# Two images side by side in TensorE for the MLP of a windowed-attention block

## The edit

The `hid` buffer gets twice its size, two buffers of two images. The loops of TensorE and ScalarE go by strips. fc1 reads only the 64 rows of its image, weights and data, and writes to banks 4 and 5 for even strips, 0 and 1 for odd ones. fc2 of both images of a strip is issued back to back, once both Gelus are done.

```diff
-        hid = sb("hid", [128, 2, SC])
+        hid = sb("hid", [128, 2, 2, SC])
...
 # ScalarE
-                for u in range(UNITS):
-                    act.wait_ge(s_f1, pr * UNITS + u + 1)
-                    if u >= 2:
-                        act.wait_ge(s_f2, pr * UNITS + u - 1)
-                    nc.scalar.activation(hid[:, u % 2, :], ps[:, 4 + u % 2, 0:SC], ACT.Gelu, bias=vec[:, FB1:FB1 + 1]).then_inc(s_g, 1)
+                for s in range(STRIPS):
+                    for i in range(2):
+                        act.wait_ge(s_f1, pr * UNITS + 2 * s + i + 1)
+                        if s >= 2:
+                            act.wait_ge(s_f2, pr * UNITS + 2 * s - 2)
+                        nc.scalar.activation(hid[:, s % 2, i, :], ps[:, (0 if s % 2 else 4) + i, 0:SC], ACT.Gelu,
+                                             bias=vec[:, FB1:FB1 + 1]).then_inc(s_g, 1)
...
 # TensorE
-                for u in range(UNITS + 1):
-                    n1 = pr * UNITS + u
-                    if u < UNITS:
-                        s = u // 2
+                def hidden_bank(s, i):
+
+                    return (0 if s % 2 else 4) + i
+
+                for s in range(STRIPS + 1):
+                    if s < STRIPS:
                         pe.wait_ge(s_xm, pr * STRIPS + s + 1)
-                        if u >= 2:
-                            pe.wait_ge(s_g, n1 - 1)
-                        mm(ps[:, 4 + u % 2, 0:SC], wfc1[:, u % 2, :], xc[:, s * SC:s * SC + SC], start=True, stop=True).then_inc(s_f1, 1)
-                    if u >= 1:
-                        s, i = (u - 1) // 2, (u - 1) % 2
-                        pe.wait_ge(s_g, n1)
                         if s >= 2:
-                            pe.wait_ge(s_x3, pr * STRIPS + s - 1)
-                        mm(ps[C * i:C * i + C, 6 + s % 2, 0:SC], wfc2[:, :], hid[:, (u - 1) % 2, :], start=True, stop=True).then_inc(s_f2, 1)
+                            pe.wait_ge(s_g, pr * UNITS + 2 * s - 2)
+                        for i in range(2):
+                            r = slice(C * i, C * i + C)
+                            mm(ps[:, hidden_bank(s, i), 0:SC], wfc1[r, i, :], xc[r, s * SC:s * SC + SC], start=True, stop=True).then_inc(s_f1, 1)
+                    if s >= 1:
+                        pe.wait_ge(s_g, pr * UNITS + 2 * s)
+                        if s >= 3:
+                            pe.wait_ge(s_x3, pr * STRIPS + s - 2)
+                        for i in range(2):
+                            mm(ps[C * i:C * i + C, 6 + (s - 1) % 2, 0:SC], wfc2[:, :], hid[:, (s - 1) % 2, i, :], start=True, stop=True).then_inc(s_f2, 1)
```

## The program it belongs to

```python
# block 0: windows of 7x7, 4 heads, DIM = 64
xw2 = xw + attention(layernorm(xw)) @ proj_w + proj_b
xn2 = _layernorm(xw2, ln2_g, ln2_b)
mlp = gelu(xn2 @ fc1_w + fc1_b, approximate=False) @ fc2_w + fc2_b   # 64 -> 128 -> 64
xw3 = xw2 + mlp
# block 1: low = 2x2 mean, high = x - upsampled low; 1x1 convolutions, batch norm, PReLU
# block 2: channel gate, top 38 of 64, drops a box about each maximum
# block 3: attention over all 3136 positions of an image, 8 query/key channels, residual
```

## Where the time went without the edit

| | |
|---|---|
| median of the runs | 8955.06 us |
| the profiled execution: its time | 8959.69 us |
| the profiled execution: its span | 8957.9 us |
| mean granted TensorE clock | 0.927 |
| TensorE (PE) busy | 7989.9 us, 89% |
| VectorE (DVE) busy | 5768.0 us, 64% |
| ScalarE (ACT) busy | 4812.0 us, 54% |
| GpSimd (POOL) busy | 3931.4 us, 44% |
| chain that ended last, by engine | PE 67%, DVE 15%, ACT 7%, issue 6%, POOL 5% |

### Its profile

The page is one execution under the profiler, slowest core; times in us unless marked ns, Lnnn a source line. Parts: engine busy times, 40 slices in busy tenths (PEclk is TensorE's granted clock), DMA queues, the critical chain, the costliest instruction groups (busy, mean ns, idle before and its releaser), DMA issues.

```text
span 8957.9 us, 241760 instructions
## 1 busy us (share of the span) xinstructions
PE 7989.9 (89%) x105962; PEld 4081.8 (46%) x105962; DVE 5768.0 (64%) x10040; ACT 4812.0 (54%) x9108; POOL 3931.4 (44%) x2309
## 2 busy tenths in 40 slices
PE   5898988979889898998979989799897998979989
PEld 3344444445444354453544535445354453544534
DVE  3665757667576675766757667575665756657566
ACT  3464554545545455564555646555465554655645
POOL 1352544526345263452634526254362543625436
PEclk9898998989989899998998989899898998989989
DMA  0000000000000000000000000000000000000000
GB/s 13 9 9 8 2 9 9 9 8 2 16 2 9 8 2 16 2 9 8 2 16 2 9 8 2 16 2 9 8 2 16 2 9 8 2 16 2 9 1 9
DMA packets 14556, 67.84 MB, mean 8 GB/s; under 512 B 8672, under 2 KB 9408, under 8 KB 9408
## 3 DMA queue, kind: packets, MB, share of 16 engines
q1 hardware_dynamic: 13504, 52.37, 1.6%
HBM read 26.67 MB, written 25.69 MB: 6 GB/s over the span
## 4 chain that ended last, share of the span: by engine, by line
PE 67%; DVE 15%; ACT 7%; issue 6%; POOL 5%; SPq 1%; POOLq 0%; DMA 0%; ACTq 0%; DVEq 0%
PE ps L893 20%; PE ps L860 12%; PE ps L882 10%; PE ps L904 5%; DVE nm L1239 4%; POOL psum L415 3%; DVE nmax L1063 3%; PE ps L789 2%; PE ps L783 2%; DVE ex L1072 2%; PE ps L821 2%; ACT vh L484 2%; PE ps L685 1%; PE ps L666 1%; PE ps L841 1%
## 5 line engine op out<-in xcount | busy, mean ns | idle before, releaser
L1239 DVE TENSOR_REDUCE nm<-ps 128x1 f32<-128x448 f32 x5600 | 3326.8, 621 | 1238.7 <-PE ps L860 1215.6
L415 POOL TENSOR_TENSOR psum<-p 128x896 f32<-128x896 f32 x1344 | 2825.0, 2102 | 2396.3 <-ACT p L602 2396.3
L602 ACT ACTIVATE p<-ps 128x448 f32<-128x448 f32 (+1 forms) x5600 | 2734.6, 541 | 1888.3 <-PE ps L882 1830.5
L893 PE MATMUL ps<-p,vt 128*32 128x448 f32 x22400 | 2749.3, 543 | 7.6 <-ACT acc L609 6.0
L860 PE MATMUL ps<-kst,qst 96*32 96x448 bf16 x21952 | 2289.1, 379 | 108.5 <-DVE nm L1239 107.8
L882 PE MATMUL ps<-qst,kst 99*32 99x448 bf16 x21952 | 1718.8, 356 | 13.2 <-ACT qst L590 13.2
L860 PEld LDWEIGHTS ps<-kst,qst 96*32 96x32 bf16 x21952 | 699.6, 96 | 1244.0 <-DVE nm L1239 536.8
L882 PEld LDWEIGHTS ps<-qst,kst 99*32 99x32 bf16 x21952 | 717.5, 97 | 671.9 <-issue 197.2
L893 PEld LDWEIGHTS ps<-p,vt 128*32 128x32 f32 x22400 | 751.8, 111 | 465.8 <-ACT p L602 118.2
L904 PE MATMUL ps<-psum,ones 128*32 128x224 f32 x10752 | 824.0, 353 | 14.1 <-POOL psum L420 14.1
L378 POOL TENSOR_TENSOR ex<-ex,rden 128x784 f32<-128x784 f32 x256 | 383.3, 1519 | 913.8 <-DVE rden L1085 913.8
(11 more groups left out here) (188 smaller groups left out, 8356.2 us busy)
## 6 DMA issues: line engine op xcount, KB each, us to landing
x<-in_x SPq DMA_DIRECT2D x16, 1568.0 KB, 6.5
out<-y SPq DMA_DIRECT2D x16, 1568.0 KB, 5.1
vec<-in_qkv_b SPq DMA_DIRECT2D x24, 0.1 KB, 1.5
sel<-in_sel SPq DMA_DIRECT2D x1, 144.0 KB, 2.4
spread<-in_spread SPq DMA_DIRECT2D x1, 128.0 KB, 2.4
wproj<-in_proj_w SPq DMA_DIRECT2D x8, 4.0 KB, 1.6
wfc<-in_fc_w SPq DMA_DIRECT2D x3, 32.0 KB, 2.1
wqk<-in_WqT SPq DMA_DIRECT2D x6, 2.0 KB, 1.9
```

The lines of the kernel that those rows point to most:

```text
L415: nc.gpsimd.tensor_tensor(psum2[:, kk % RS, :, :], p[:, 2 * kk % RING, :, :], p[:, (2 * kk + 1) % RING, :, :], ALU.add).then_inc(s_p2s, 1)
L602: nc.scalar.activation(p[0:m, t % RING, i, :], ps[0:m, score_bank(b, t, i), 0:BQ], ACT.Exp).then_inc(s_p, 1)
L893: last = mm(ps[r:r + 32, 4, 0:BQ], vt[:, t, r:r + 32], p[:, t % RING, r // C, :], start=t == 0, stop=t == TILES - 1)
L1239: v.tensor_reduce(nm2[0:m, g, i, e:e + 1], ps[0:m, chunk_bank("chunk", n), 0:EC], X_AXIS, ALU.max).then_inc(s_m, 1)
```

## On the chip

New time over old: 0.9857, so faster.

| | before | after |
|---|---|---|
| median | 8962.76 us (4 runs, 8954.16 to 8977.19) | 8834.49 us (4 runs, 8823.75 to 8851.85) |
| ratio | | 0.9857, 95% interval 0.9833 to 0.9881 |
| the profiled execution: time, span | 8959.69, 8957.9 us | 8826.38, 8824.6 us |
| mean granted TensorE clock | 0.927 | 0.920 |

What follows compares the result with a forecast made beforehand. TensorE bounds the MLP; with matmuls side by side VectorE sets the pace. Saving 13.6 us for each of 16 pairs, 218 us, less about 20 us for first strips and slower clock, gives 8760 us, range 8705 to 8845 us.

Steps and rivals of the forecast that it cites:

- TensorE bounds the stage, and two matmuls will lie side by side: MLP, first Gelu to last residual add: paired fc1 and fc2 matmuls overlap, a strip costs TensorE 1.66 us, not 3.32.
- Then VectorE sets the pace, 3.63 us for two strips: MLP after the change: VectorE's residual adds and high-pass subtraction take 3.63 us for two strips and limit the stage.
- the length of the MLP stage before and after, with the allowance for it: MLP's last add at 228.3 us, not 241.90: 13.6 us for each of 16 pairs, less about 20 us.
- The first residual add: MLP start: the first add can start near 216.8 us, two Gelus and 0.80 us after the first Gelu at 214.78.
- The strongest way to slower: Stretch from 300 to 350 us at clock 0.50: 30 us more costs about 15 us a pair, near 8980 us; slower 0.03.

## Review

### Why the prediction came out too fast

**The main cause of the outcome.** The MLP went from 26.44 to 16.65 us a pair, 157 us in all, because neighbouring matmuls now lie side by side in TensorE's array. The parts were taken one by one: with the new buffers and waits but nothing side by side the stage took 25.2 us, with fc2 alone side by side 17.8 us, with fc1 too 16.65 us (15.8 us in pairs with only a short slow-clock stretch). So the buffers are worth 1.2 us, fc2's overlap 7.5 us and fc1's 1.1 us. Two things keep the second overlap small. VectorE takes over: with fc1 side by side in all strips but the first, and the clock up, the stage took 15.0 us, 2.8 us under 17.8. And side by side in the first strip too, it came with a slow clock in all 16 pairs, which took 1.7 us of the 2.8 back. The energy pass of block 3 and block 1 gave 26 us back, and the profile's span fell by 133 us, the median by 128 us (8962.76 to 8834.49).

**TensorE bounds the stage, and two matmuls will lie side by side: right.** The prediction said 1.66 us a strip in place of 3.32 us, from score matmuls of 32 rows that overlapped. In the chain of after four records took 0.81 and four 0.86 us, 1.67 us together. The Trainium skill, TensorE: Matmul & The Clock Gate, Part 3 (Packing small matmuls), states that small matmuls placed in different tiles of the array run concurrently. The trace agrees, here for a pair of 64 rows and one of 64 columns.

**Then VectorE sets the pace, 3.63 us for two strips: right.** In after, once TensorE is ahead, the residual adds of one pair of strips begin 3.5 to 3.6 us behind those of the pair before. The Trainium skill, TensorEngine Tiling (Array Packing), section PSUM Bottleneck, says that tiling speeds up TensorE but not what empties PSUM behind it; the trace bears it out, with VectorE's waits for fc2 down from 194.8 to 41.4 us.

**The step that failed: the length of the MLP stage before and after, with the allowance for it.** The prediction set a stage of 27.7 us against one of 14.2 us, 13.6 us a pair, and took off 20 us in all, 1.3 us a pair, for first strips and clock. The saving was 9.8 us a pair, in place of 12.3 us after the allowance: 40 us of the 67 us that were missed (195 us forecast, 128 measured). Three terms were wrong, and together they cost more than the allowance:

- The stage before was read from the first pair. There, as in 2 other pairs, the clock fell to 0.50 about 2 us behind the first Gelu; the other 13 pairs took 26.1 us, and the mean was 26.4 us. That is 1.3 us a pair, 21 us in all, which was never there to save.
- The first residual add was to start 2.0 us after the first Gelu and the second right behind it, at 2.6 us. Where the clock stayed up (the first strip's fc1 put back on all 128 rows, 12 pairs) they started at 2.1 and 3.7 us, and the stage took 15.0 us: the second strip's fc2 stands behind the third strip's fc1 in TensorE's order. That is 0.8 us a pair.
- The clock was at 0.50 at the first Gelu in all 16 pairs of after, and these first matmuls ran at half speed. In a good pair the two adds started at 2.8 and 4.6 us; from the second on the stage took 11.3 us, against 11.5 us in the prediction. In nine pairs the slow stretch was longer and the stage 17.1 to 17.4 us. The mean, 16.65 us, is 1.7 us a pair above 15.0.

The other 26 us went back in block 1 and the energy pass.

Why the clock falls there was tried. fc1 of the first two strips is all that TensorE has to do in the 3 us before the first Gelu, and side by side the first strip's takes 0.93 us in place of 1.58. With that one alone put back on all 128 rows the clock fell there in 4 pairs, not 16. But the clock then fell around the start of block 1 in all pairs, and what was won was lost there. That the side-by-side fc1 brings the fall is shown by this; whether by its shorter time or by the rows that it fills is not: the kernel before was busy for 1.58 us of those 3 us, after for 1.59.

**The strongest way to slower, a longer stretch at half clock in the energy pass: the right place, the wrong rule.** The prediction tied it to less TensorE work in the MLP, and gave it 3 chances in 100 and a cost of 15 us a pair. It cost 18 us in all. The energy pass, block 3's first pass over the scores, has two sorts of length, 60 to 62 us and 68 to 74 us, in both kernels: before had 5 short ones of 16, after 4. Which it gets is not a matter of how much TensorE did in the MLP: with the MLP at half clock throughout (fc1 and fc2, each filling half the array, issued one at a time by turns, 9219.7 us) 12 passes were short. With 1.9 us of idle work added to each pair of after the kernel took 8754.15 us, 80 us less, with 11 short passes; with fc1 on all rows it took 8741.76 us, with 13 short ones, though its MLP was 1.1 us longer. What goes with the length is where the pass begins against the clock's changes. Each of the 128 passes of the eight profiles begins at half clock, and how far into the pass that stretch ends sorts the lengths without an exception: for example 44 passes at 7.45 to 8.70 us took 60.4 to 61.9 us, and 15 at 8.76 to 9.30 us took 73.8 to 74.1 us. So, near such a border, an edit anywhere ahead that shifts the pass by a tenth of a microsecond against these changes should move its length by 13 us. This was read from the traces afterwards; no run set the start of a pass to a chosen place. The prediction's sum had no term for the pass, and its total over the 16 pairs ranged from 1012 to 1135 us in the eight profiles, a spread as large as the change under study.

**The range held in part by luck.** The same kernel, measured again, took 8854.63 us, above the upper end of 8845 us. And with 1.9 us of idle work added it came out at 8754.15 us, beside the forecast of 8760 us, through energy passes that the forecast did not count. What the energy passes add or take away is enough to put the time inside the range or outside it.

### What to carry to other kernels

Two matmuls of half the array, issued back to back with both inputs ready, cost one; look then at the engine behind, which caps what a second such overlap can give. Take the start of a stage from its own order of instructions, not from its steady pace, and its length before from all its repeats, not from the first. Where a stage switches between two lengths by the clock, compare stage by stage over all repeats: three variants here ended 90 to 110 us under what their own edits add up to, and the total alone would have credited the wrong edit.

### What the runs showed of the hardware that was not expected

- Busy time alone did not bring TensorE's clock up. With 64-row and 64-column matmuls one at a time, TensorE was busy for 44.60 of 44.80 us at a granted clock of 0.51, 1.2 GHz for the whole stage; the same order with fc1 on all 128 rows, nothing else changed, had 1.00, 2.4 GHz, and 25.0 us. The Trainium skill, TensorE: Matmul & The Clock Gate, Part 1 (What's actually happening), says that activity releases the throttle, by how busy the engine has been. Here it was busy throughout and was not released, so the measurement decides: with the same order, the rows that fc1 fills made the difference. With the halves side by side (after) the clock came back to 1.00 within the stage.
- More work made a kernel faster: 1.9 us a pair added to the chain took the median from 8834.49 to 8754.15 us, mainly because 11 instead of 4 of 16 energy passes ran at a mean clock of 0.75 or more.
- The length of a stage can hang on less than 0.1 us: an energy pass whose first slow-clock stretch ended 8.68 us into it took 60.6 us, one in which it ended at 8.76 us took 73.8 us.
- The same kernel, after, gave 8834.49 us and at another time 8854.63 us; the energy passes of its two profiles took 69.65 and 70.94 us in the mean, 21 us for 16 pairs, as other passes came out short or long.
